# Attention output formed with positions on the partitions, and what follows it

### Which function is being tuned?

```python
# x, ctx: (32, 64, 512): batch, channel, position
def xattn(q, k, v):                       # q = layernorm(x), k = v = ctx; 8 heads of 64
    qh, kh, vh = heads(Wq @ q), heads(Wk @ k), heads(Wv @ v)
    qh = softmax(qh, axis=channel) * 64 ** -0.5
    kh = softmax(kh, axis=position)
    context = einsum('bhdn,bhen->bhde', kh, vh)
    out = einsum('bhde,bhdn->bhen', context, qh).reshape(b, 512, -1)
    out = Wo @ out + bo[:, None]          # back to 64 channels
    norm = max(sqrt(sum(out * out, axis=channel)), 1e-12)
    return out / norm * g * 8
x1 = x + xattn(layernorm(x), ctx, ctx)
s = relu(S_top * alpha + beta)
W = U_top * s @ Vh_top + U_tail * S_tail @ Vh_tail + (U_r * S_r) * relu(D) @ R @ Vh_r
return x1 + layernorm(x1) @ W.T + bias    # over the 512 positions
```

### Which lines change?

The product for o swaps its operands: a 128 x 128 tile of `qT` is the weight, G (64 columns) is what moves, and o has 128 positions on the partitions and 64 channels along the row. The sum of squares is then a reduction along the row on VectorE, and the reciprocal norm is a scalar per partition. g and bo become rows; bo / 8 is added to G on GpSimd. x comes in a second time with positions on the partitions (`x_t`, 512 KB), and x1 is formed in that layout, which the last product reads; x1 is still turned over once for its statistics and the final sum. The transposes of q units 9 to 15 are done as 64 x 64 halves into the banks of K. Scaling VO goes from VectorE to ScalarE, normalising x from ScalarE to VectorE. All four order lists are rewritten (the list of TensorE is in full below).

```diff
 TENSOR_ORDER = ordered("""
-    warm_up0 k_logit0 warm_up1 k_turn0 k_logit1 k_turn1 vo_product0 q_logit0 k_turn2 k_logit2 q_shift0 q_shift1
-    k_turn3 q_logit1 k_logit3 k_turn4 q_shift2 q_shift3 k_turn5 q_turn0 q_logit2 k_turn6 k_logit4 k_turn7 q_turn1
-    m_product0 q_turn2 k_turn8 k_logit5 q_logit3 k_turn9 q_turn3 m_product1 m_product2 m_product3 q_turn4 k_logit6
-    k_turn10 q_logit4 q_turn5 g_product0 k_turn11 q_turn6 k_logit7 k_turn12 q_turn7 q_logit5 k_turn13 o_all0 o_all1
-    k_turn14 o_all2 o_all3 q_turn8 k_turn15 q_logit6 rank_left0 square_sum0 q_turn9 m_product4 m_product5 m_product6
-    m_product7 norm_rows0 q_logit7 g_product1 q_turn10 w_product0 w_product1 w_product2 w_product3 w_product4
-    w_product5 w_product6 x1_turn0 q_turn11 w_product7 q_turn12 w_product8 w_product9 w_product10 w_product11
-    w_product12 q_turn13 o_part1 o_part2 q_turn14 w_product13 w_product14 q_turn15 square_sum1 w_product15
-    square_sum2 o_part3 norm_rows1 norm_rows2 ffn_all0 square_sum3 ffn_all1 ffn_all2 x1_turn1 x1_turn2 norm_rows3
-    ffn_all3 ffn_half0 ffn_half1 x1_turn3 ffn_half2 ffn_half3 ffn_half4 ffn_half5 ffn_half6 ffn_half7
+    warm_up0 k_logit0 warm_up1 k_turn0 k_logit1 k_turn1 q_logit0 vo_product0 k_turn2 q_shift0 k_logit2 q_shift1
+    k_turn3 q_logit1 k_turn4 k_logit3 q_shift2 q_shift3 q_turn0 k_turn5 q_logit2 q_turn1 k_turn6 k_logit4 q_turn2
+    k_turn7 q_logit3 q_turn3 m_product0 m_product1 q_turn4 k_turn8 k_logit5 q_logit4 k_turn9 m_product2 m_product3
+    q_turn5 k_turn10 k_logit6 k_turn11 g_product0 q_logit5 k_turn12 q_turn6 k_logit7 k_turn13 q_turn7 o_all0 o_all1
+    o_all2 k_turn14 o_all3 q_turn8 k_turn15 rank_left0 q_logit6 q_turn9 m_product4 m_product5 m_product6 m_product7
+    q_turn10 w_product0 g_product1 q_logit7 q_turn11 w_product1 w_product2 w_product3 w_product4 w_product5
+    w_product6 w_product7 w_product8 w_product9 q_turn12 o_part1 x1_turn0 q_turn13 w_product10 w_product11
+    w_product12 w_product13 w_product14 q_turn14 w_product15 q_turn15 o_part2 x1_turn1 o_part3 ffn_all0 ffn_all1
+    ffn_all2 ffn_all3 x1_turn2 x1_turn3 ffn_half0 ffn_half1 ffn_half2 ffn_half3 ffn_half4 ffn_half5 ffn_half6
+    ffn_half7
 """)
...
+WHOLE_TURNS = 9
...
 q_turn(v):
                 for t in range(TILES):
-                    last = pe.transpose(ps_qt[:, t * P:(t + 1) * P], qn[v % 2][:, 2 * t:2 * t + 2, :], ident[:])
+                    if v < WHOLE_TURNS:
+                        last = pe.transpose(ps_qt[:, t * P:(t + 1) * P], qn[v % 2][:, 2 * t:2 * t + 2, :], ident[:])
+                    else:
+                        for h in range(2):
+                            r = slice(h * C, (h + 1) * C)
+                            last = pe.transpose(ps_kt[:, h, t * C:(t + 1) * C], qn[v % 2][r, 2 * t:2 * t + 2, :], ident[r, r])
...
-            def o_product(p, t, bank_at, q_at):
+            def o_product(p, j, bank_at):
                 for b in range(2):
-                    last = pe.matmul(bank_at[b * C:(b + 1) * C, :], G_sb[:, p, t, b, :], qT[2 * p + b][:, t, q_at],
-                                     start=(t == 0), stop=(t == TILES - 1))
+                    for t in range(TILES):
+                        last = pe.matmul(bank_at[:, b * C:(b + 1) * C], qT[2 * p + b][:, t, j * P:(j + 1) * P], G_sb[:, p, t, b, :],
+                                         start=(t == 0), stop=(t == TILES - 1))
...
-            def square_sum(n):
-                    last = pe.matmul(ps[:, 2 * i:2 * i + 2], o_sq[p][:, j * P:(j + 1) * P], batch_of[:], start=True, stop=True)
-            def norm_rows(n):
-                        last = pe.matmul(ps[b * C:(b + 1) * C, i * P:(i + 1) * P], rnorm[:, p, j, b:b + 1].to_broadcast([P, C]),
-                                         ident[:], start=True, stop=True)
...
 ScalarE:
-                act.activation(x_nrm[:, p, :], x_cen[:, p, :], ACT.Identity, scale=rstd1[:, p:p + 1]).then_inc(x_nrm_ok, 1)
+                    act.activation(VO[:].rearrange("p (t s) a o -> p t s a o", s=2)[r, :, side, b, :],
+                                   ps[r, 0:TILES * C].rearrange("p (t o) -> p t o", t=TILES),
+                                   ACT.Copy, scale=SCALE).then_inc(vo_ok, 1)
-            def o_bias(n):
-                act.activation(o_sb[p][:, span(js)], o_bank[n][:, out_at(n)], ACT.Identity,
-                               bias=cols_sb[:, COL_BO:COL_BO + 1]).then_inc(o_ok[p], 1)
...
 VectorE:
+                dve.tensor_scalar(x_nrm[:, p, :], x_pair[:, p, :], mv1[:, p, 0:1], rstd1[:, p:p + 1],
+                                  ALU.subtract, ALU.mult).then_inc(x_nrm_ok, 1)
+            def o_gain(n):
+                dve.tensor_tensor(channels(o_g[p][:, span(js)]), channels(o_bank[n][:, out_at(n)]),
+                                  g_row[:].unsqueeze(1).to_broadcast([P, 2 * len(js), C]), ALU.mult).then_inc(og_ok[p], 1)
+            def ssq_total(n):
+                dve.tensor_reduce(ssq[:, p, js[0]:js[-1] + 1, :].rearrange("p j b -> p (j b)"), channels(o_sq[p][:, span(js)]),
+                                  AX.X, ALU.add).then_inc(ssq_sum[p], 1)
+            def o_scale(_):        # pair 0: times the reciprocal norm
+            def residual(n):       # pair 1
+                for j in js:
+                    for b in range(2):
+                        cols = slice(j * P + b * C, j * P + (b + 1) * C)
+                        last = dve.scalar_tensor_tensor(out=x1T[1][:, cols], in0=o_g[1][:, cols], scalar=rnorm[:, 1, j, b:b + 1],
+                                                        in1=xT[:, 1, cols], op0=ALU.mult, op1=ALU.add)
+            def x1_bias(n):        # was on GpSimd
+                dve.tensor_tensor(x1b[p][:, span(js)], x1_bank[n][:, turned_at(n)], bias_bc[:, span(js)], ALU.add).then_inc(x1b_ok[p], 1)
...
 GpSimd:
+            def x1_low(_):         # pair 0, was on VectorE
+            def g_bias(p):
+                pool.tensor_tensor(G, G, bo_row[:].unsqueeze(1).to_broadcast([P, 2 * TILES, C]), ALU.add).then_inc(g_sb, 1)
```

More of the change, by code:

```diff
@@ L31 @@
 R_ROWS = R_GROUPS[-1] + R_INT
-COL_G, COL_BO, COL_S, COL_ALPHA, COL_BETA, COLS = 0, 1, 2, 2 + R_TILES, 3 + R_TILES, 4 + R_TILES
+COL_G, COL_BO, COL_S = 0, C, 2 * C
+COL_ALPHA, COL_BETA, COLS = COL_S + R_TILES, COL_S + R_TILES + 1, COL_S + R_TILES + 2
 R4_V, R4_U, R4_R, R4_S, R4_D = 0, N, 2 * N, 2 * N + R_ROWS, 2 * N + R_ROWS + 1
@@ L72 @@
[L72 to L76, removed]
@@ L77 @@
-    q_exponent12 w_high0 q_exponent13 q_copy10 q_copy11 x1_high0 q_exponent14 q_copy12 q_exponent15 q_copy13 o_bias1
-    w_high2 o_square1 o_square2 q_copy14 o_bias2 q_copy15 w_high3 o_square3 o_bias3 x1_high1 x1_high2 x1_high3
+    k_exponent0 k_exponent1 k_copy0 k_copy1 k_exponent2 k_exponent3 k_copy2 vo_scale0 q_exponent0 q_exponent1
+    k_copy3 k_exponent4 k_exponent5 vo_scale1 k_copy4 q_exponent2 q_exponent3 q_copy0 k_copy5 k_exponent6
+    k_exponent7 q_copy1 k_copy6 v_sum0 q_exponent4 q_copy2 k_copy7 k_exponent8 v_sum1 q_copy3 k_exponent9
@@ new lines @@
+    q_exponent5 q_exponent6 q_exponent7 k_copy8 q_copy4 rank_sum0 v_centre0 k_copy9 k_exponent10 k_exponent11
+    q_copy5 k_copy10 m_copy0 q_exponent8 k_copy11 k_exponent12 k_exponent13 v_centre1 k_copy12 q_copy6 v_high0
+    k_copy13 q_copy7 q_exponent9 k_exponent14 k_exponent15 rank_right0 q_exponent10 k_copy14 o_square0 q_copy8
+    k_copy15 v_sum2 q_exponent11 u_high0 v_sum3 v_centre2 v_centre3 q_copy9 v_high1 v_high2 m_copy1 u_high1 u_high2
+    q_copy10 v_high3 u_high3 q_copy11 q_exponent12 q_exponent13 q_exponent14 w_high0 q_exponent15 x1_high0 q_copy12
@@ L79 @@
+    q_copy13 w_high2 o_square1 q_copy14 w_high3 q_copy15 o_square2 o_square3 x1_high1 x1_high2 x1_high3
 """)
 VECTOR_ORDER = ordered("""
[L81 to L94, removed]
+    k_maximum0 k_maximum1 x_stats0 x_moments0 x_variance0 x_normal0 k_maximum2 k_maximum3 q_maximum0 q_maximum1
@@ new lines @@
+    x_stats1 k_maximum4 k_maximum5 q_total0 q_total1 q_inverse0 q_maximum2 q_maximum3 singular0 x_moments1
+    q_inverse1 k_maximum6 k_maximum7 x_variance1 q_total2 q_total3 q_inverse2 q_inverse3 q_maximum4 q_maximum5
+    q_subtract4 q_subtract5 k_maximum8 q_total4 k_maximum9 q_inverse4 q_maximum6 q_maximum7 q_subtract6 q_subtract7
+    rank_core0 k_inverse0 x_normal1 q_total5 q_total6 singular1 q_total7 q_inverse5 q_inverse6 k_maximum10
+    k_maximum11 q_maximum8 q_maximum9 q_subtract8 rank_scale0 q_subtract9 rank_scale1 singular2 q_inverse7
@@ new lines @@
+    k_maximum12 k_maximum13 q_total8 offset0 g_normal0 q_maximum10 rank_basis0 rank_basis1 k_maximum14 k_maximum15
+    q_inverse8 q_total9 q_subtract10 q_maximum11 k_inverse1 rank_rest0 q_inverse9 rank_core1 q_subtract11 q_total10
+    gain0 q_inverse10 o_gain0 ssq_total0 q_total11 ssq_clamp0 u_low0 rank_split0 q_inverse11 rank_split1 q_maximum12
+    q_maximum13 q_subtract12 q_subtract13 u_low1 u_low2 u_low3 q_maximum14 q_subtract14 g_normal1 q_total12 w_low0
```

(216 more changed lines are left out.)

57 lines of the change are left out of this document (18 added, 39 removed).

### What does the profiler show before the change?

How to read it: one execution, slowest core, us unless ns; L and a number is a source line. 1 busy time by engine, 2 the same in 40 slices (tenths; PEclk the granted TensorE clock), 3 DMA queues, 4 the chain that set the end, 5 groups by cost and what they waited for, 6 DMA issues and landing times.

```text
span 88.6 us, 2055 instructions; the slowest of 8 cores (87.4 to 88.6 us)
## 1 busy us (share of the span) xinstructions
PE 78.9 (89%) x577; PEld 49.4 (56%) x577; DVE 65.1 (74%) x143; ACT 57.1 (64%) x124; POOL 37.6 (42%) x46
## 2 busy tenths in 40 slices
PE   1998688699879999999999999799999999999930
PEld 1743463435355525566335634578878688975930
DVE  3005599989999998999983499998999701684750
ACT  1402667768999999999998999934473275412100
POOL 4400020040464144530228588937994490707610
PEclk9999999999999999999999999999999999999999
DMA  0789999993100000000000000000000000000033
GB/s 11 135 113 291 337 329 276 274 339 133 43 0 0 0 0 7 0 0 0 0 0 7 4 7 0 0 0 0 7 0 0 0 0 0 0 7 0 0 117 123
DMA packets 2387, 5.68 MB, mean 64 GB/s; under 512 B 388, under 2 KB 900, under 8 KB 2120
## 3 DMA queue, kind: packets, MB, share of 16 engines
q1 hardware_dynamic: 2376, 5.55, 21.8%
HBM read 5.02 MB, written 0.52 MB: 63 GB/s over the span
## 4 chain that ended last, share of the span: by engine, by line
PE 62%; issue 8%; DMA 8%; DVE 8%; ACT 5%; SPq 1%; DVEq 1%; POOL 1%; POOLq 1%; ACTq 0%
PE ps_kl L566 13%; PE ps_qt L490 8%; DMA x_pair<-first 8%; PE ps_q L473 7%; PE ps_mo L496 6%; PE ps_kl L419 6%; PE ps_kt L430 5%; PE ps_mo L445 4%; PE ps_kl L574 4%; PE ps_kt L496 2%; DVE vr_r L860 2%; ACT ekT L648 1%; PE ps_kt L528 1%; PE ps_mo L456 1%; PE ps_kl L569 1%
## 5 line engine op out<-in xcount | busy, mean ns | idle before, releaser
L344 POOL TENSOR_TENSOR qn<-eq,rec_q 128x512 f32<-128x512 f32 x16 | 16.5, 1042 | 26.4 <-DVE rec_q L788 22.2
L764 DVE TENSOR_REDUCE neg_max_k<-ps_kl 128x1 f32<-128x512 f32 x16 | 10.5, 681 | 6.0 <-PE ps_kl L419 5.6
L642 ACT ACTIVATE ek<-ps_kl,neg_max_k 128x512 f32<-128x512 f32 x16 | 11.0, 695 | 5.0 <-DVE neg_max_k L764 5.0
L667 ACT ACTIVATE qT<-ps_qt 128x512 f32<-128x512 f32 x16 | 9.6, 598 | 3.9 <-PE ps_qt L490 3.9
L430 PEld LDWEIGHTS ps_kt<-ident,ek 64*128 64x128 f32 x128 | 6.1, 138 | 8.6 <-issue 8.6
L648 ACT ACTIVATE ekT<-ps_kt 128x512 f32<-128x512 f32 x16 | 9.7, 603 | 1.9 <-PE ps_kt L430 1.6
L784 DVE TENSOR_REDUCE sum_q<-eq 128x8 f32<-128x512 f32 x16 | 10.3, 669 | 0.5 <-ACT eq L662 0.5
L419 PE MATMUL ps_kl<-c_in,wk_sb 64*128 64x512 f32 x32 | 9.5, 670 | 1.0 <-ACT ek L642 0.8
L490 PE MATMUL ps_qt<-ident,qn 128*128 128x128 f32 x64 | 10.3, 283 | 0.0
L473 PE MATMUL ps_q<-wq_sb,x_nrm 64*128 64x512 f32 x32 | 8.8, 627 | 1.0 <-ACT eq L659 0.7
L490 PEld LDWEIGHTS ps_qt<-ident,qn 128*128 128x128 f32 x64 | 7.0, 142 | 4.5 <-issue 3.9
(11 more groups left out here) (132 smaller groups left out, 148.9 us busy)
## 6 DMA issues: line engine op xcount, KB each, us to landing
v_sb<-v_t SPq DMA_DIRECT2D x1, 1024.0 KB, 14.6
u_sb<-u_t SPq DMA_DIRECT2D x1, 1024.0 KB, 16.8
ctxT<-ctx_t SPq DMA_DIRECT2D x1, 512.0 KB, 7.9
r_sb<-r SPq DMA_DIRECT2D x1, 290.6 KB
c_in<-first SPq DMA_DIRECT2D x1, 256.0 KB, 3.7
x_pair<-first SPq DMA_DIRECT2D x1, 256.0 KB, 7.1
wq_sb<-first SPq DMA_DIRECT2D x1, 256.0 KB, 7.2
vo_sb<-vo_w SPq DMA_DIRECT2D x1, 256.0 KB, 7.6
```

The costliest lines, as they stand in the source:

```text
L344: pool.tensor_tensor(qn[v % 2][:], eq[v % 3][:], rec_q[:, v, :].unsqueeze(2).to_broadcast([P, HEADS, DH]), ALU.mult).then_inc(q_norm, 1)
L642: act.activation(ek[k % 4][:], ps_kl[k % 2][:], ACT.Exp, bias=neg_max_k[:, k:k + 1], accum_out=sum_k[:, b // 2, t, b % 2:b % 2 + 1]).then_ ...
L667: act.activation(qT[b][:, :, j * P:(j + 1) * P], ps_qt[:].rearrange("p (t n) -> p t n", t=TILES), ACT.Copy).then_inc(q_sb, 1)
L764: dve.tensor_reduce(neg_max_k[:, k:k + 1], ps_kl[k % 2][:], AX.X, ALU.max, negate=True).then_inc(k_max, 1)
```

### What were the times without the change?

| | |
|---|---|
| time, median of 3 runs | 90.66 us (90.62 to 92.05) |
| the profiled execution's own time | 90.15 us |
| its span on the slowest core | 88.6 us |
| spans of all cores | 87.4 to 88.6 us |
| granted TensorE clock, both dies | 1.000 |
| TensorE matmuls busy | 78.9 us, 89% |
| TensorE weight loads busy (overlap the matmuls) | 49.4 us, 56% |
| VectorE busy | 65.1 us, 74% |
| ScalarE busy | 57.1 us, 64% |
| GpSimd busy | 37.6 us, 42% |
| TensorE share of the chain that ended last | 62% |

### What was expected?

The prediction took TensorE to bound the kernel where the change acts: +5.3 - 1.5 - 2.1 - 0.5 = +1.2 us there, less 0.8 us taken back, gives +0.4 us. It forecast 91.0 us, range 88.7 to 93.0 us.

### Did it help?

The kernel now needs 3.0% more time.

| | before | after |
|---|---|---|
| time, us | 90.7 | 93.4 (1.0297 times before, 95% interval 1.0224 to 1.0369) |
| profiled execution: time / span of slowest core, us | 90.15 / 88.6 | 92.88 / 91.3 |
| TensorE matmuls busy, us | 78.9 | 82.1 |
| TensorE weight loads busy, us | 49.4 | 55.5 |
| VectorE / ScalarE / GpSimd busy, us | 65.1 / 57.1 / 37.6 | 68.0 / 55.3 / 35.7 |

The change made the kernel 3% slower, about 2.7 us.

A forecast was written before the change was run, and what follows sets the result against it.

The forecast's parts named there:

- TensorE bounds the kernel: Where the change acts, TensorE is busy without a gap from 30 to 40 us and 70 to 75 us, so its time counts.
- The weight load, not the 64 moving columns: In the swapped product for o, loading each new 128 x 128 weight tile was taken as the limit of a record.
- That price is 0.10 us: Swapped product for o on TensorE: 64 records a pair at 0.10 us, 12.8 us in all, or 5.3 us more.
- The old form of the product: Products for o before the swap: 1.87 us for half a pair, 3.75 us for a pair, 7.5 us in all.
- The sums of squares give back 1.5 us: Sums of squares leave TensorE: 0.80 us for pair 0, about 1.5 us for both pairs.
- the spreading of the norm 2.1 us: Spreading of the norm leaves TensorE: 1.04 us for pair 0, about 2.1 us for both pairs.
- the halved transposes 0.5 us: Halved transposes on TensorE may give back 0.5 us.
- Fewer waits and a shorter end: TensorE's 1.0 us idle between 20 and 30 us and two trips fewer at the end, against VectorE's additions: 0.8 us back.
- VectorE's new work: Reductions, the bias sum and a scaling go to VectorE late in the kernel, about 3 us by estimate.

### Why was the prediction wrong?

The prediction was 91.0 us with a range of 88.7 to 93.0 us, in effect no change. The kernel took 93.4 us, 2.7 us more than before. **The main cause is the swapped product for o: each of its 128 records loads a new 128 x 128 weight at about 0.114 us, 14.6 us in all against 7.5 us before, on an engine that sets the end. With this product alone swapped in the kernel before, the kernel took 97.6 us against 91.0 us.** The forecast had that product as its largest term and sized it too small.

- *TensorE bounds the kernel, so the sum is a sum of TensorE time.* Right. With half of the product's records left out of the changed kernel, about 7.2 us less work, the ratio to before fell from 1.030 to 0.945, about 7.7 us within some 1 us; by the trace TensorE's stretch from that product to its last one was 6.8 us shorter.
- *The weight load, not the 64 moving columns, is the price of a record.* Right. With 128 instead of 64 moving columns in half of the records, the product took the same 14.6 us. The Trainium skill says in "TensorE: Matmul & The Clock Gate", section "LDWEIGHTS (loading the stationary operand)", that a load takes its columns divided by 1.2, in nanoseconds, whatever the rows: an estimate of 107 ns for 128 columns and 53 ns for 64. For weights of 128 rows and 128 columns the trace agrees: 0.114 us a record. The 0.054 us before (0.87 us for 16 records with 64-column weights) fits too, but decides little: 128 columns moved behind each of those loads, and in the same product a record took 0.118 us with 256 moving columns and 0.234 us with 512, so the moving columns may have set that pace. On the rows it does not hold for the price of a record: the halved transposes have weights of 64 rows and 128 columns, in turn from the two halves of the partitions, and took 0.39 / 8 = 0.049 us each.
- *That price is 0.10 us, so the product costs 5.3 us more.* This is the step that failed: the term was mis-sized, and it measured 0.114 us and 7.1 us. The 0.10 us was the 0.80 us of the 8 records of the sums of squares divided by 8. The mean of a short run takes in what happens at its ends, and can be off either way: in the changed kernel two runs of 16 records of this product took 1.93 and 1.73 us, 0.121 and 0.108 us a record. The difference of two runs leaves the ends out. In the chain of before, 4 records of the sums of squares took 0.34 us, and (0.80 - 0.34) / 4 = 0.115 us; in the changed kernel and the one with half of the records, 32 against 16 records give (3.72 - 1.93) / 16 = 0.112 us. Times 128 that is 14.3 to 14.7 us, against 14.6 us measured. (The old form of the product was sized right at 7.5 us, though pair 1 has 48 records in its parts, not 16.)
- *The sums of squares give back 1.5 us, the spreading of the norm 2.1 us, the halved transposes 0.5 us.* Right in the main. In the chain before, the sums are 0.80 + 0.34 + 0.12 + 0.12 = 1.4 us; the spreading is 0.97 us by starts for pair 0 and 0.44 + 0.24 + 0.37 us for pair 1, 2.0 us. The seven transposes went from 0.44 to 0.59 us each to 0.39 us, at about 0.7 us together. That makes 4.1 us. From the kernel with the swap alone to the changed kernel, TensorE's stretch from the first product for o to its last product fell by 3.7 us (49.5 to 45.7 us). The three parts were not run one by one.
- *Fewer waits and a shorter end take back 0.8 us more.* Somewhat too much for the slowest core, which sets the time. From the start of the last matmul to the end of the span it is 3.5 to 3.8 us before and 3.0 to 3.3 us after, about 0.6 us less: before, the chain there runs through the last part's x1, its variance and GpSimd, and after it runs on TensorE up to the final sum. TensorE's idle time between 20 us and 30 us did fall from 1.0 to 0.5 us, but over the whole start the waits gave 0.7 us where x landed early but only 0.1 us where it landed late (from VectorE's first statistics of x to the first product for o, 33.2 and 32.6 us before, 32.5 us after), and the slowest core is one with a late x. VectorE's new work was sized well (65.1 to 68.0 us busy).

Put together: 7.1 us for the product, less 4.1 us for what left TensorE, is 3.0 us. On core 6, one of the slowest of both kernels, TensorE's stretch from the first product for o to its last product grew by 3.2 us, the end after it is 0.6 us shorter, and the first product starts 0.1 us later: 2.7 us, as measured. The forecast was 0.4 us more than before, the time 2.7 us more; of the 2.3 us between them 1.8 us is the product. The orientation is what cost it. With G as the weights, the two batches' products went to the two halves of the output partitions and 128 to 512 columns moved behind each load; with q as the weights, every load serves 64 columns. The Trainium skill advises exactly the form of the kernel before: in "TensorEngine Tiling (Array Packing)", section "When to Use Tiling", a moving operand of 64 columns or fewer is to be swapped with the stationary one and column-tiled. The 7.1 us between the two forms bear that out here.

### What carries over to other kernels?

Before swapping the operands of a matmul, count weight loads, not only columns: here a float32 record with a 128 x 128 weight cost 0.114 us whether 64 or 128 columns moved. A swap that removes two helper products and shortens the chain can still lose, if the engine that sets the end pays for the loads. To price a record from a trace, take the difference of a long and a short run of the same shape; dividing one short run by its count takes in what its ends share with their neighbours. An idle gap early in a pipeline of many engines is not a gain by itself: filling one of 1.64 us only moved the wait. And before putting a difference between two profiles down to the change, look at all cores: 0.4 us at the start was only an input that had landed later on the core that was looked at.

### What did the runs show of the hardware?

Doubling the moving columns of half of the records from 64 to 128, at the upper clock, changed none of the product's five stretches by more than 0.01 us. So up to 128 float32 columns ride free behind a load of a 128 x 128 weight. The step is about the same with 2 moving columns (0.115 us, from the sums of squares before).

Records with smaller weights were twice as fast: 0.054 us with 128 rows and 64 columns (128 moving columns, the two batches in turn to the two halves of the output partitions), 0.049 us with 64 rows and 128 columns (64 moving columns, in turn from the two halves of the input partitions). No run here shows whether that is the smaller size or the taking of turns.

The column of weight loads in the table of stretches hints at a bound by loads (9.04 us of 10, where the 10 us from 40 us on had 5.21 us before), and the matmul column, at 10.00 us both before and after, does not. It is a hint only: between 60 us and 70 us before, where records with 512 moving columns took 0.23 us each, it stood at 7.95 us.
